# Attention by tiles of 128 queries: queries projected by tile, x tiles 2 and 3 taken amid the first projections

### What does this kernel compute?

```python
def _bitlinear(x, w):
    scale = jnp.mean(jnp.abs(w))
    q = jnp.round(jnp.clip(w / (scale + EPS), -1.0, 1.0))
    return x @ (q * scale).T

h = _layernorm(x)
q, k, v = (h @ W.T + b for W, b in ((Wq, bq), (Wk, bk), (Wv, bv)))   # split into 32 heads of 16
scores = jnp.where(causal, einsum('bhqd,bhkd->bhqk', q, k) / 4, -inf)
out = einsum('bhqk,bhkd->bhqd', softmax(scores), v)
x = x + out @ Wo.T + bo
h = _layernorm(x)
x = x + _bitlinear(_bitlinear(h, w_gate) * _bitlinear(h, w_up), w_down)   # I = 1376
```

### What does the change do?

Queries are projected by tile of 128, in twice as many matmuls of half the columns, the first tile's from x tiles 0 and 1 alone. The loop that brought in four x tiles ahead of everything is gone: its steps (statistics, normalise, transpose, evict) are letters of the orders now, tiles 2 and 3 amid the first projections. Wk and Wq are loaded by blocks of 128 outputs and Wv by halves, x tiles 2 and 3 after the first of them, each with a semaphore of its own. There are 3 and 4 probability buffers (the last shares memory with Wv). All orders and banks are new, and a unit waits once for each semaphore that releases its banks. Its core:

```diff
-PROBS = (2, 3)
-XT_BANK = 4
-FIRST_FILL = (13, 3, 3)
-FILL_BANK = 3
+PROBS = (3, 4)
+FIRST_FILL = (13, 3)
+FILL_BANK = 7
...
+    "X": [("fill", 0), ("x", 0), ("fill", 1), ("x", 1), ("x", 2), ("x", 3)],
+    "k": chunks("k", 0), "K": chunks("k", 1),
+    "q": chunks("q", 0), "Q": chunks("q", 1),
+    "v": chunks("v", 0), "V": chunks("v", 1),
...
+DVE_KINDS = {
+    "a": [("stats", t) for t in range(NT)],
+    "n": [("norm", t) for t in range(NT)],
...
 PE_ORDER = (
-    "KKVVVKVmvKvmvrvvMvvfkvkrkskkqkMkKkKqkqkfkwkRRqqvqvqmKvKvvqrmvVsvVrVfVwvVqVqmqVqmrsVVVVrfVmfsfmsrowrs"
-    "foMfsKKRMKKKsKKMKoRoFRFMSFySMRgFgFSSFgRMFgRSFOSSSnOOgOgnnnnnnynnnngggNgggNNNNNNNUUNNNUUUUUUUUU"
-)
+    'XXXXqkqqkvqkkvvvkqqqvkmvqvkvXXkqVrqqqsKVmVKKKVQrQQQsMMkkqkKqqkqvKvmQvQKKRvmuQrVwQVrVVmmvVkwkkksvrvsV'
+    'usrVvumQVQQQsuumrQKQQQKsrusKKwRSMKKSKKRMuUUuMVRVVoooSVRoSMSURMSUUxRMUSgROSgOUUgdOOggdxgddgggdgdgeefe'
+    'defgfedefddedefefeffefff')
 DVE_ORDER = (
-    "qVmmrvMvrMwRRqmvqrmjjrjjVwvmqrmVrVmjjjjmrwrjjjjMRMjjjjMRuRzMJyJMJiJRiJJJJRiMRiJJJJJJJJiuizyYiiiiiiYY"
-)
+    'aannqvaannmvqrqmrVQMMqmvRmrwQrVmmwrjjjjvrmQVjjmrQjrjjjRwMRjjMjjJjJMjRJJVRbMcRMJJJRlMJJJRJJppJJJJbclp'
+    'pppppppppyyy')
 ACT_ORDER = (
-    "kKxxaekaakaxxakataKtatxxtaaaetxxaxxaxxaetxxttxxettKttKttXXXXEXyXgXXigXXiEXXgiXXgiEXXEgigiygigigigigg"
-    "ii"
-)
+    'XXkXXxxkaKxxakaaaKaeaatxxkxxxxaaeaxxaaexaxxxKyytyyKeEtttyyyytyEytyyEhtyytgiyygEggithitigtgigggiiigtg'
+    'itgiii')
 POOL_ORDER = (
-    "hxxxxGGGGGGGGhbxxGGGGGGGdxxGxxxdxTxxTTTTxxTdduXXXXXXXDXiXXiXXDiXXiXXDDiuiiiiiii"
-)
+    'ppppxxhGGhxxGxxxxGGxGGxdxGxxGxGXxGTXXXdxdbdTGXXGzGXXGDGXXXXTXTXDiDXXDziiiTiiTiiiiii')
...
-            sp.dma_start(wk0_sb[:], wk0).then_inc(wk0_loaded, 16)
-            sp.dma_start(wq0_sb[:], wq0).then_inc(wq0_loaded, 16)
+            def load_qk(dst, src, loaded, n):
+                sp.dma_start(dst[:, n, :], src[:, n, :]).then_inc(loaded[n], 16)
+
+            def load_v(half):
+                sp.dma_start(wv_sb[:, half, :, :], wv[:, half, :, :]).then_inc(wv_loaded[half], 16)
+
+            load_x(0)
+            load_x(1)
             sp.dma_start(columns[:], cols).then_inc(cols_loaded, 16)
-            sp.dma_start(wv_sb[:], wv).then_inc(wv_loaded, 16)
+            load_qk(wk_sb, wk, wk_loaded, 0)
+            load_qk(wq_sb, wq, wq_loaded, 0)
+            load_v(0)
             sp.dma_start(bv_sb[:], bv.partition_broadcast(P)).then_inc(bv_loaded, 16)
-            for dst, src in ((wk_sb, wk), (wq_sb, wq)):
-                sp.dma_start(dst[:], src).then_inc(wqk_loaded, 16)
+            load_qk(wk_sb, wk, wk_loaded, 1)
+            load_qk(wq_sb, wq, wq_loaded, 1)
+            load_x(2)
+            load_x(3)
+            load_v(1)
+            for n in range(2, BLOCKS):
+                load_qk(wk_sb, wk, wk_loaded, n)
+                load_qk(wq_sb, wq, wq_loaded, n)
...
+            def statistics(tt):
+                v.wait_ge(x_loaded[tt], 16)
+                dve.bn_stats(stats[:, tt, :], xa[:, tt, :]).then_inc(stats_ready, 1)
+                moments(tt, 1.0, stats_ready, mv_ready, var_ready, tt)
+
+            def normalise(tt):
+                v.wait_ge(rstd_ready, tt + 1)
+                dve.tensor_scalar(xa[:, tt, :], xa[:, tt, :], mv[:, tt, 0:1], rstd[:, tt:tt + 1],
+                                  ALU.subtract, ALU.mult).then_inc(xn_ready, 1)
...
-            for tt in range(NT + 1):
-                if tt < NT:
-                    v.wait_ge(x_loaded[tt], 16)
-                    dve.bn_stats(stats[:, tt, :], xa[:, tt, :]).then_inc(stats_ready, 1)
-                    moments(tt, 1.0)
-                if tt:
-                    v.wait_ge(rstd_ready, tt)
-                    dve.tensor_scalar(xa[:, tt - 1, :], xa[:, tt - 1, :], mv[:, tt - 1, 0:1], rstd[:, tt - 1:tt],
-                                      ALU.subtract, ALU.mult).then_inc(xn_ready, 1)
-            v.wait_ge(cols_loaded, 16)
...
-            def queries(n, c):
+            def queries(qt, n, c):
                 if c == 0:
-                    open_bank(("q", n))
-                    if n == 0:
-                        pe.wait_ge(wq0_loaded, 16)
-                        pe.wait_ge(xT_ready, NT)
-                    else:
-                        pe.wait_ge(wqk_loaded, 32)
-                i = mm(unit_bank(("q", n))[:, 0:LQ], qk_weight(wq0_sb, wq_sb, n, c), xT[:, c, SHARE - 1::SHARE],
+                    pe.wait_ge(wq_loaded[n], 16)
+                    pe.wait_ge(xT_ready, 2 * qt + 2)
+                    open_place(("q", qt, n))
+                i = mm(place(("q", qt, n), 0, P), wq_sb[:, n, P * c:P * c + P], xT[:, c, LQ * qt + SHARE - 1:LQ * (qt + 1):SHARE],
                        start=(c == 0), stop=(c == NC - 1))
                 if c == NC - 1:
-                    i.then_inc(q_ps, 1)
+                    i.then_inc(q_ps[qt], 1)
...
-            for n in range(NT - 1):
-                keep_busy(FIRST_FILL[n])
-                x_transposed(n)
-            for c in range(NC // 2):
-                keys(0, 0, c)
-            x_transposed(NT - 1)
-            for c in range(NC // 2, NC):
-                keys(0, 0, c)
-            for c in range(NC):
-                queries(0, c)
             for kind, *x in PE_PLAN:
-                if kind in ("k", "K"):
-                    keys("kK".index(kind), *x)
-                elif kind in ("v", "V"):
-                    value("vV".index(kind), *x)
-                else:
-                    work[kind](*x)
-
-
-_INS = ["xk", "cols", "wk0", "wq0", "wk", "wq", "wv", "bv", "wo", "bo", "wg", "wu", "wd"]
+                work[kind](*x)
```

More of the change, by code:

```diff
@@ L68, with chunks @@
 UNITS = QT * len(ROWS)
[L69 to L74, removed]
+def chunks(kind, part, count=BLOCKS):
+    return [(kind, part, n, c) for n in range(count) for c in range(NC)]
+PE_KINDS = {
+    "X": [("fill", 0), ("x", 0), ("fill", 1), ("x", 1), ("x", 2), ("x", 3)],
+    "k": chunks("k", 0), "K": chunks("k", 1),
+    "q": chunks("q", 0), "Q": chunks("q", 1),
+    "v": chunks("v", 0), "V": chunks("v", 1),
+    "w": [("wsum", m) for m in range(3)],
+    "x": [("x2", n) for n in range(QT)],
+    "g": [("gu", u) for u in range(UNITS)],
+    "d": [("dn", 0, 0, c) for c in range(NI)],
+    "e": [("dn", 1, 0, c) for c in range(NI)],
+    "f": [("dn", 1, 1, c) for c in range(NI)],
+}
@@ new lines @@
+DVE_KINDS = {
+    "a": [("stats", t) for t in range(NT)],
+    "n": [("norm", t) for t in range(NT)],
+    "w": [("wsum", m) for m in range(3)],
+    "b": [("resid", n) for n in range(QT)],
+    "c": [("norm2", n) for n in range(QT)],
+    "l": [("x2l", n) for n in range(QT)],
+    "p": [("product", u) for u in range(UNITS)],
+    "y": [("y", n) for n in range(len(OUTS))],
+}
+ACT_KINDS = {
+    "X": [("x", t) for t in range(NT)],
+    "a": [("abs", n) for n in range(len(RAW))],
+    "t": [("sign", n) for n in range(len(RAW))],
+    "h": [("x2h", n) for n in range(QT)],
+    "g": [("gate", u) for u in range(UNITS)],
+    "i": [("high", u) for u in range(UNITS)],
+}
@@ L75 @@
+POOL_KINDS = {
+    "p": [("rsqrt", t) for t in range(NT)],
     "h": [("weigh", n) for n in range(HALVES)],
-    "a": [("abs", n) for n in range(len(RAW))],
-    "w": [("wsum", m) for m in range(3)],
+    "b": [("xbo",)],
     "G": [("round", n, h) for n in range(GU_RAW) for h in range(2)],
     "T": [("round_down", n) for n in range(GU_RAW, len(RAW))],
[L80 to L90, removed]
-}
[L92 to L100, removed]
+    "z": [("rsqrt2", n) for n in range(QT)],
@@ new lines, with upper @@
+    "i": [("low", u) for u in range(UNITS)],
+}
+for qt in range(QT):
+    def upper(letter, qt=qt):
+        return letter.upper() if qt else letter
+    quads = range(QUADS)
+    PE_KINDS |= {upper("m"): [("max", qt, t) for t in quads], upper("r"): [("row", qt, t) for t in quads],
+                 upper("s"): [("score", qt, t) for t in quads], upper("u"): [("sums", qt, t) for t in quads],
+                 upper("o"): [("wo", qt, c) for c in range(NC)]}
+    DVE_KINDS |= {upper("q"): [("q", qt, n) for n in range(BLOCKS)], upper("v"): [("v", qt, n) for n in range(NT)],
+                  upper("m"): [("max", qt, t) for t in quads], upper("r"): [("row", qt, t) for t in quads],
+                  upper("j"): [("join", qt, n, what) for n in range(BLOCKS) for what in JOIN]}
+    ACT_KINDS |= {upper("k"): [("k", qt, n) for n in range(BLOCKS)],
+                  "xy"[qt]: [("exp", qt, t, n) for t in quads for n in range(PAIRS)],
+                  upper("e"): [("even", qt, n) for n in range(BLOCKS)]}
+    POOL_KINDS |= {upper("x"): [("mask", qt, t, n) for t in quads for n in range(PAIRS)],
+                   upper("d"): [("divide", qt, n) for n in range(BLOCKS)]}
@@ L129, with plan @@
[L129 to L133, removed]
[4 rows of a table added]
+def plan(order, kinds):
+    left = {k: list(x) for k, x in kinds.items()}
+    return [left[k].pop(0) for k in order]
+PE_PLAN, DVE_PLAN = plan(PE_ORDER, PE_KINDS), plan(DVE_ORDER, DVE_KINDS)
```

(155 more changed lines are left out.)

175 lines of the change are left out of this document (65 added, 110 removed), and 8 rows, old and new, of the table PE_BANKS.

### What did one profiled run look like?

How to read it: one execution, slowest core, us unless ns; L and a number is a source line. 1 busy time by engine, 2 the same in 40 slices (tenths; PEclk the granted TensorE clock), 3 DMA queues, 4 the chain that set the end, 5 groups by cost and what they waited for, 6 DMA issues and landing times.

```text
span 140.4 us, 4027 instructions; the slowest of 8 cores (136.7 to 140.4 us)
## 1 busy us (share of the span) xinstructions
PE 130.0 (93%) x1574; PEld 98.2 (70%) x1574; DVE 79.3 (56%) x257; ACT 80.3 (57%) x138; POOL 57.2 (41%) x115
## 2 busy tenths in 40 slices
PE   5989979999999999779779997999999999999992
PEld 5978845768776876556265545889978766499981
DVE  0681256907448849396873996795375366432221
ACT  4035020499899997768874888727957603224310
POOL 7530000400499789423993016315554321203330
PEclk9999999999999999977977999999999999999999
DMA  4999999999999800000000000000000000010002
GB/s 123 192 309 285 361 324 314 325 290 298 306 399 385 282 29 5 0 5 0 0 2 5 0 0 0 5 5 0 5 5 0 5 5 0 0 75 5 2 5 75
DMA packets 5602, 15.54 MB, mean 111 GB/s; under 512 B 624, under 2 KB 880, under 8 KB 5456
## 3 DMA queue, kind: packets, MB, share of 16 engines
q1 hardware_dynamic: 5584, 15.28, 34.2%
HBM read 14.76 MB, written 0.52 MB: 109 GB/s over the span
## 4 chain that ended last, share of the span: by engine, by line
PE 76%; DVE 11%; issue 4%; DMA 4%; POOL 1%; SPq 1%; DVEq 0%
PE ps L861 14%; PE ps L782 10%; PE ps L771 9%; PE ps L795 9%; PE ps L810 8%; PE ps L823 7%; PE ps L874 7%; PE ps L758 5%; DVE ps L565 4%; DMA xa<-in_xk 4%; PE ps L840 3%; PE ps L802 2%; DVE stats L663 1%; POOL probs L399 1%; DVE mx L565 1%
## 5 line engine op out<-in xcount | busy, mean ns | idle before, releaser
L565 DVE CUSTOM_DVE_ANT_0 ps<-ps,future 128x256 f32<-128x256 f32 (+1 forms) x64 | 33.7, 589 | 14.3 <-PE ps L795 14.3
L466 ACT ACTIVATE probs<-ps 128x384 f32<-128x384 f32 (+1 forms) x32 | 20.9, 702 | 14.2 <-PE ps L810 14.1
L399 POOL TENSOR_SCALAR_AFFINE_SELECT probs<-probs 128x128 f32<-128x128 f32 (+1 forms) x48 | 15.2, 338 | 27.8 <-ACT probs L466 27.8
L771 PE MATMUL ps<-xT,wk_sb 128*128 128x256 f32 x64 | 19.1, 412 | 0.0
L782 PE MATMUL ps<-wv_sb,xT 128*128 128x256 f32 x64 | 18.0, 393 | 0.0
L810 PEld LDWEIGHTS ps<-q_sb,k_sb 32*128 32x128 f32 x384 | 12.8, 190 | 7.2 <-issue 5.6
L795 PE MATMUL ps<-k_sb,q_sb 32*128 32x256 f32 (+1 forms) x128 | 15.6, 555 | 2.2 <-DVE mx L565 0.8
L810 PE MATMUL ps<-q_sb,k_sb 32*128 32x128 f32 (+1 forms) x384 | 14.7, 282 | 2.7 <-issue 1.0
L771 PEld LDWEIGHTS ps<-xT,wk_sb 128*128 128x128 f32 x64 | 11.6, 198 | 4.4 <-issue 2.8
L425 POOL TENSOR_TENSOR il<-inter,ih 128x256 f16<-128x256 f32 (+1 forms) x12 | 7.5, 629 | 15.2 <-ACT ih L510 15.2
L782 PEld LDWEIGHTS ps<-wv_sb,xT 128*128 128x128 f32 x64 | 11.2, 189 | 3.5 <-issue 1.8
(11 more groups left out here) (82 smaller groups left out, 248.7 us busy)
## 6 DMA issues: line engine op xcount, KB each, us to landing
wg_sb<-in_wg SPq DMA_DIRECT2D x4, 688.0 KB, 17.0
wu_sb<-in_wu SPq DMA_DIRECT2D x4, 688.0 KB, 24.5
wd_sb<-in_wd SPq DMA_DIRECT2D x5, 512.0 KB, 14.6
xa<-in_xk SPq DMA_DIRECT2D x4, 256.0 KB, 4.3
wv_sb<-in_wv SPq DMA_DIRECT2D x1, 1024.0 KB, 10.1
wo_sb<-in_wo SPq DMA_DIRECT2D x1, 1024.0 KB, 25.9
wk_sb<-in_wk SPq DMA_DIRECT2D x1, 768.0 KB, 11.9
wq_sb<-in_wq SPq DMA_DIRECT2D x1, 768.0 KB, 13.5
```

Of the source, the lines that this page charges most:

```text
L399: pool.affine_select(out=part, in_=part, compare_op=ALU.is_ge, fill=0.0, base=SHARE - 1, pattern=[[0, part.shape[1]], [SHARE, DIAG]], chan ...
L466: act.activation(probs[qt][t % PROBS[qt]][:, 2 * n:2 * n + 2, 0:SCOLS[qt]], ps[:, bank:bank + 2, 0:SCOLS[qt]], ACT.Exp, scale=HD ** -0.5). ...
L565: dve.tensor_tensor_reduce(out=part, in0=part, in1=future[:, lo:L], scale=1.0, scalar=NEG, op0=ALU.add, op1=ALU.max, accum_out=mx[e][:, qt ...
L771: i = mm(unit_bank(("kK"[half], n))[:, 0:LQ], qk_weight(wk0_sb, wk_sb, n, c), xT[:, c, LQ * half:LQ * half + LQ], start=(c == 0), stop=(c ...
```

### How long did it take before?

| what | value |
|---|---|
| median of 3 runs | 140.71 us (140.49 to 141.75) |
| profiled execution, span of its slowest core | 140.4 us (cores 136.7 to 140.4) |
| TensorE busy | 130.0 us, 93% |
| VectorE, ScalarE, GpSimd busy | 79.3, 80.3, 57.2 us |
| TensorE's share of the chain that ended last | 76% (VectorE 11%, DMA 4%, issue 4%) |
| DMA | 15.54 MB, nearly all within the first 50 us |

### Did it help?

Faster: a run takes 1.1% less time than it did.

The kernel after takes 138.88 us (median of 20 executions, 137.87 to 157.19), the one before 141.76 (20 executions, 139.37 to 143.31); the ratio is 0.989, 95% interval 0.985 to 0.993. The time of an execution is the span of its slowest core and 1.8 to 2.0 us more, so spans can be compared directly: 140.4 before, 136.7 after in the profiled executions.

The account below looks back on a forecast made before the run. TensorE was taken to bound the kernel, busy in 130.0 of 140.4 us. From 140.7 us, 1.5 for the start and 2 for the middle were taken off, giving 137.2 us, range 133.5 to 141.

Parts of the forecast that it names:

- Queries from tiles 0 and 1 at about 9.7 us: Start: first queries need x tiles 0 and 1 alone and begin at about 9.7 us, against 13.11 before.
- Only short waits for the loads: Start: loads by block put 256 to 512 KB in front of each need, so only short waits were expected.
- a lead of some 1.5 us: Start: by 13.1 us the new kernel has done about 3.4 us of early TensorE work, the old about 1.9.
- 1.9 us of this work done by 13.1 us in the kernel before: Start: two transposes and one key block, about 1.9 us of TensorE work, done by 13.1 us before the change.
- the 3.4 of the new kernel: Start: about 3.4 us of the early TensorE work done by 13.1 us in the changed kernel.
- Late x tiles 2 and 3 in front of the first maximum, the way to a slower kernel: Start: loads some 4 us late delay VectorE's maxima past 19.04 us, TensorE starves, about 142.5 us; slower by over 1%: 0.14.
- Splitting the queries by tile costs little: Query projection: twice the matmuls at half the columns was claimed to cost little; no size was given.
- About 2 us to be had from the 7 in the middle: 60 to 90 us: earlier maxima and extra probability buffers recover about 2 us of 3.9 idle and 3.4 lowered clock.
- The sum of 1.5 for the start and 2 for the middle: Whole kernel: 140.7 less 1.5 at the start less 2 in the middle gives 137.2 us.

### Why was the prediction right in its direction and wrong in its size?

The change makes the kernel faster by 1.1% (ratio 0.989, 0.985 to 0.993); 137.2 us was forecast from 140.7, a gain of 2.5%. Main cause, in two parts. The new orders together with one more probability buffer per tile close most of TensorE's gaps in the middle: on the slowest cores its idle time from 60 to 90 us falls from 3.85 to 1.28 us, and cores at full clock end at 133.5 us instead of 137.3 (medians). Against this, the loads by block are slow: they read 2 or 4 KB pieces at a pitch of 8 KB, between 8 and 12 us at 88 to 242 GB/s where the kernel before had 268 to 333, and the slowest core gives back about 5 us at the start. It ends at 136.7 us; with the same blocks contiguous in HBM, and nothing else altered, cores at full clock end at 131.9 (median).

Point by point:

- **Queries from tiles 0 and 1 at about 9.7 us: right.** They begin at 9.44. VectorE normalises tile 1 at 6.51 us instead of 8.32.
- **Only short waits for the loads, and so a lead of some 1.5 us: wrong, and the step that failed.** It was argued that 256 to 512 KB stood in front of each need. On the slowest core TensorE waited 1.30 us for the second block of Wk and 1.18 for that of Wq, and the first maximum starts at 21.35 us, 2.3 later than the 19.04 before. The time that this costs shows in the windows: between 8 and 20 us TensorE is busy 8.79 of 12 us (3.27, 2.70, 2.82) with a clock of 0.61 in the last four; with contiguous blocks it is 11.27 at full clock. The difference is 2.5 us of idling, and by an estimate at most 0.39 x 4 = 1.6 us of clock, up to 4.1 of the 4.8 to 5 us that lie between 136.7 and 131.7 to 131.9. With contiguous blocks the waits are gone, but the lead is smaller than forecast: the first maximum starts at 17.35 to 18.88 us over 16 cores (median 17.79), against 18.08 to 19.20 over the eight before (median 18.34).
- **1.9 us of this work done by 13.1 us in the kernel before: too little, which also makes the lead too large.** The trace of its slowest core has, without a gap from 10.38 to 13.11 us, two sets of transposes and the key block in two halves (the first is the row at 10.87, 1.03 us long): 2.7 us. Against the 3.4 of the new kernel that leaves a lead of 0.7 us, near the 0.55 by which the medians of the first maximum differ.

```profile
10.38 0.66 PE L744 MATMUL ps<-ident,xa 128*128 128x128 f32 x4
...
11.73 0.60 PE L744 MATMUL ps<-ident,xa 128*128 128x128 f32 x4
...
12.17 1.03 PE L771 MATMUL ps<-xT,wk_sb 128*128 128x256 f32 x4
```

- **Late x tiles 2 and 3 in front of the first maximum, the way to a slower kernel: came true in part.** VectorE idles 3.33 us for tile 2, whose load lands at 17.8 us, not 14 to 15; the price forecast was 142.5 us, and the gain of the middle covered it.
- **Splitting the queries by tile costs little: a term left out of the sum.** At full clock TensorE is busy 9.4 us with 32 query matmuls of 256 columns before, and 10.9 with 64 of 128 after; all three projections together take 45.6 and 47.2 us. These 1.6 us are as much as the lead that was hoped for.
- **About 2 us to be had from the 7 in the middle: too small.** By the profiled slowest cores it is 2.6 us of idling (3.85 less 1.28) and 3.4 us of clock (0.17 x 20), 6.0 of 7.3. With the new orders and the old buffers full-clock cores end at 136.9 us, not 133.5, since ScalarE waits 4.2 us for sums to free a buffer; with the new buffers and the old orders they end at 137.25, as before (137.3). An order that runs scores further ahead of the sums needs the buffer, and a buffer without such an order is not used. That closing the gaps is what brought the clock back is not shown: before, two cores with the gaps (busy 7.76 and 7.78 us in 60 to 70) kept the full clock, as did all eight with the old orders and the new buffers.
- **The sum of 1.5 for the start and 2 for the middle: wrong in both terms.** On cores at full clock whose loads are in time the gain is 5.4 us (137.3 to 131.9) and not 3.5. With the buffers of before, the three cores of the profiled execution that waited for no load after the first queries ended at 135.7 to 136.1: some 4 of the 5.4 us hang on the extra buffer. The slowest core then gives back 4.8 us (136.7 less 131.9). The gain at the start was put too high and the one in the middle too low, and that the measured 138.88 us lies within 2 us of 137.2 is luck.

The Trainium skill, page "DMA: Bandwidth & Descriptors", section "Latency and other measured facts", has copies of 128 partitions at 207 GB/s with a row pitch of 512 KiB, at 103 with 4 MiB, and at 214 with 4 MiB padded by 4 KiB. This case shows the like at a far smaller pitch: 8 KB rows gave 88 to 242 GB/s, rows padded to 10 KB gave 250 to 318. The Trainium skill calls its mechanism there, channels of the HBM that coincide, an inference; the runs here tell pitch from piece size, and no more.

What stays open is why the slowness strikes some cores and not others, and why the broadcast read of the bias adds to it. With the buffers of before, the same pitched loads ran at 85 to 309 GB/s, and only two cores of eight were as late as the slowest here. With the bias as 128 rows and pitched blocks the kernel took 137.27 us (ratio 0.970), part of the way.

### What carries over to other kernels?

When a load is cut into blocks, lay each block contiguous in HBM, or pad the rows (8 KB to 10 KB did it here), before counting on the rate of whole rows; a DMA share of 0.84 beside 88 GB/s was the sign of it here. Give an order that runs ahead its buffers, and test orders and buffers apart as well as together: here the change without the buffers gave 0.4 us on a core at full clock (137.3 to 136.9, medians), the buffers alone nothing, and both together 3.8 (137.3 to 133.5). Where the slowest of 8 cores counts, read the start of all cores: those with the slowest loads set this time.

### What did the runs show that had not been expected?

- DMA engines busy 0.84 of the time at 88 GB/s, with pieces at a pitch of 8 KB beside the broadcast read; a pitch of 10 KB with the same pieces and the same read gave 280.
- Waiting for loads can cost twice: after TensorE had been idle for 1.30 and 1.44 of 12 to 16 us on cores 0 and 5, their mean clock in 16 to 20 was 0.61 and 0.57, part of it at 1.2 GHz. Core 1 idled 1.04 us there and kept the full clock. The Trainium skill, page "TensorE: Matmul & The Clock Gate", section "Loop structure matters more than you think", has a long DMA wait in front of every matmul lower the clock by half; the rows of cores 0 and 5 agree.
- With the loads in time TensorE is busy without a gap from 12 to 20 us (4.00 of each 4), and in the padded run the clock is then granted at 0.81 to 0.86 from 16 to 20 us and 0.81 from 20 to 25, on all eight cores, though the engine did not idle. Cores with contiguous blocks showed the same work at 1.00. Whether the dense start brings it about was not tried; until that is known, the 131.9 us of a full-clock core is no promise for the chip, whose median with contiguous or padded blocks was about 153 us.
